# Banded attention on one core: scores ahead of the preceding values, the outputs' projection ahead of the inputs'

### What is the reference?

```python
# 8 batches of 512 tokens, width 128; 16 heads of 8 columns; window of 16 tokens to each side
def _L0_attn_b_ref(x, Wq, Wk, Wv, Wo, slopes):
    q = jnp.einsum('bsd,od->bso', x, Wq).reshape(B, S, H, dk)
    k = jnp.einsum('bsd,od->bso', x, Wk).reshape(B, S, H, dk)
    v = jnp.einsum('bsd,od->bso', x, Wv).reshape(B, S, H, dk)
    scores = jnp.einsum('bqhd,bkhd->bhqk', q, k) / jnp.sqrt(jnp.asarray(dk, x.dtype))
    scores = scores + slopes[None, :, None, None] * rel[None, None]
    scores = jnp.where(window_mask[None, None], scores, -jnp.inf)
    attn = jax.nn.softmax(scores, axis=-1)
    out = jnp.einsum('bhqk,bkhd->bqhd', attn, v).reshape(B, S, D)
    return jnp.einsum('bsd,od->bso', out, Wo)
...
    x = x + _L0_attn_b_ref(_layernorm(x, axis=-1), L0_attn_b_Wq, L0_attn_b_Wk, ...)
```

### What was edited?

TensorE's order is changed and nothing else. The scores of half 0 of batch b+1, which opened turn b+1, are computed at the end of turn b, in front of the values of half 0 of batch b. The scores of half 1 now stand in front of the values of the preceding half 1 and ahead of the transposes of the outputs' norm. The outputs' projection of batch b-1 stands in front of the projections of queries and keys of batch b+1.

```diff
--- before.py
+++ after.py
@@ -1068,8 +1068,10 @@
 
             node_to_tokens(0)
             for b in range(-1, B + 2):
+                if b == 0:
+                    windowed_scores(b, 0)
                 if live_b(b):
-                    windowed_scores(b, 0)
+                    windowed_scores(b, 1)
                 if live_b(b - 1):
                     windowed_values(b - 1, 1)
                 if live_b(b - 2):
@@ -1077,21 +1079,22 @@
                     at_least(pe, bv_out, min(b + 1, B))
                     at_least(pe, xo_out, b - 2)
                     to_width(xn_out, side_bank).then_inc(xo_full, 1)
-                if live_b(b):
-                    windowed_scores(b, 1)
                 if live_b(b - 1):
                     outputs_to_width(b - 1)
                 if live_b(b + 1):
                     pe.wait_ge(y_out, b + 2)
                     pe.wait_ge(bx_done, b + 2)
                     to_width(xn, misc).then_inc(xt_full, 1)
-                    project(b + 1)
                 if live_b(b - 1):
                     project_outputs(b - 1)
+                if live_b(b + 1):
+                    project(b + 1)
                 if live_b(b + 1):
                     project_values(b + 1)
                 if live_b(b + 2):
                     node_to_tokens(b + 2)
+                if live_b(b) and live_b(b + 1):
+                    windowed_scores(b + 1, 0)
                 if live_b(b):
                     windowed_values(b, 0)
```

### What does the profiler show before the change?

The page is one execution under the profiler, slowest core; times in us unless marked ns, Lnnn a source line. Parts: engine busy times, 40 slices in busy tenths (PEclk is TensorE's granted clock), DMA queues, the critical chain, the costliest instruction groups (busy, mean ns, idle before and its releaser), DMA issues.

```text
span 3267.0 us, 71002 instructions
## 1 busy us (share of the span) xinstructions
PE 2917.2 (89%) x20799; PEld 1440.6 (44%) x20799; DVE 2409.2 (74%) x4455; ACT 2090.1 (64%) x4155; POOL 1510.3 (46%) x1660
## 2 busy tenths in 40 slices
PE   6759999999999999995545489999999999999993
PEld 5534444444444444442334334444444444444431
DVE  4548888888888888881566478888888888888852
ACT  2317777777777777773455337777777777777770
POOL 2154555554444455532443254554444455555515
PEclk9969999999999999997566579999999999999996
DMA  3144555555555555541000154555555555555522
GB/s 101 46 110 112 127 126 126 123 126 123 125 121 123 122 123 126 127 94 44 12 28 25 34 136 116 128 126 121 126 121 121 122 123 123 127 126 124 124 70 69
DMA packets 257429, 344.98 MB, mean 106 GB/s; under 512 B 63642, under 2 KB 208558, under 8 KB 238894
## 3 DMA queue, kind: packets, MB, share of 16 engines
q1 hardware_dynamic: 257326, 343.62, 44.0%
HBM read 220.25 MB, written 87.30 MB: 94 GB/s over the span
## 4 chain that ended last, share of the span: by engine, by line
PE 82%; issue 6%; POOL 5%; DVE 3%; DMA 2%; ACT 1%; SPq 1%; POOLq 0%; ACTq 0%; DVEq 0%
PE bank L957 22%; PE bank L976 21%; PE bank L983 21%; PE bank L899 3%; PE bank L933 3%; PE bank L919 3%; PE bank L930 2%; PE bank L908 2%; PE bank L1020 1%; ACT pt L1159 1%; PE bank L1033 1%; POOL rstd L606 1%; DVE negm L1342 1%; POOL arena L698 1%; PE bank L1009 1%
## 5 line engine op out<-in xcount | busy, mean ns | idle before, releaser
L1342 DVE TENSOR_REDUCE negm<-bank 128x1 f32<-128x512 f32 x3072 | 1907.6, 684 | 439.3 <-PE bank L976 437.7
L1159 ACT ACTIVATE pt<-bank 128x512 f32<-128x512 f32 x3072 | 1667.0, 595 | 620.0 <-PE bank L983 579.3
L976 PE MATMUL bank<-arena 96*128 96x512 bf16 x3072 | 1179.5, 385 | 12.5 <-DMA arena<-parts_between 5.6
L983 PE MATMUL bank<-arena 99*128 99x512 bf16 x3072 | 1168.1, 381 | 11.0 <-ACT pt L1159 7.0
L957 PE MATMUL bank<-pt,va 128*32 128x512 f32 x6144 | 766.7, 603 | 0.0
L673 POOL TENSOR_TENSOR qparts<-qh,unit 128x512 bf16<-128x512 f32 x96 | 99.8, 1039 | 953.1 <-ACT qh L1168 953.0
L983 PEld LDWEIGHTS bank<-arena 99*128 99x128 bf16 x3072 | 297.1, 97 | 501.5 <-ACT pt L1159 381.7
L976 PEld LDWEIGHTS bank<-arena 96*128 96x128 bf16 x3072 | 300.0, 98 | 448.4 <-issue 305.6
L957 PEld LDWEIGHTS bank<-pt,va 128*32 128x32 f32 x6144 | 158.0, 109 | 290.8 <-issue 290.0
L686 POOL TENSOR_TENSOR o_low<-o_low,rcp_rows 128x512 f32<-128x512 f32 x96 | 123.0, 1281 | 132.7 <-DMA rcp_rows<-reciprocals_between 132.7
L899 PE MATMUL bank<-nodes,wqk 128*128 (+2 forms) x576 | 142.3, 332 | 41.2 <-DMA wqk<-projections 41.2
(11 more groups left out here) (162 smaller groups left out, 2770.1 us busy)
## 6 DMA issues: line engine op xcount, KB each, us to landing
arena<-parts_between SPq DMA_DIRECT2D x192, 384.0 KB, 5.5
arena<-parts_between SPq DMA_DIRECT2D x192, 256.0 KB, 5.7
parts_between<-qparts SPq DMA_DIRECT2D x96, 384.0 KB, 8.2
parts_between<-kparts SPq DMA_DIRECT2D x96, 384.0 KB, 2.5
xv<-nodes SPq DMA_DIRECT2D x102, 256.0 KB, 2.3
arena<-parts_between SPq DMA_DIRECT2D x192, 128.0 KB, 6.6
rcp_rows<-reciprocals_between SPq DMA_DIRECT2D x768, 32.0 KB, 1.8
wqk<-projections SPq DMA_DIRECT2D x96, 129.0 KB, 2.1
```

The source lines that it names most:

```text
L976: mm(s_ring[((r * H + h) * C + c) % S_BANKS][:, :], stack_q[r][0:ROWS, h, c * P:(c + 1) * P], stack_k[r][0:ROWS, h, :], start=True, stop=T ...
L983: mm(t_ring[c % T_BANKS][:, :], stack_k[tr_][0:ROWS + PARTS, th, c * P:(c + 1) * P], stack_q[tr_][0:ROWS + PARTS, th, :], start=True, stop ...
L1159: nc.scalar.activation(pt[:, keep(c, tr_, th), :], t_ring[c % T_BANKS][:, :], ACT.Exp, scale=float(DH) ** -0.5).then_inc(exp_done, 1)
L1342: nc.vector.tensor_reduce(out=negm[:, r, c, h:h + 1], in_=s_ring[((r * H + h) * C + c) % S_BANKS][:, :], op=ALU.max, axis=AX.X, negate=Tru ...
```

### How long did it take before?

| what | value |
|---|---|
| median of 3 runs | 3257.53 us (3254.02 to 3258.35) |
| the profiled execution | 3268.78 us, span 3267.0 us |
| PE busy over the span | 89% |
| DVE busy over the span | 74% |
| granted TensorE clock, mean | 0.929 |
| PE busy from 1600 to 1790 us | 97.44 us of 190, clock 0.64 |
| DVE busy there | 125.86 us |
| ACT busy there | 102.00 us |
| POOL busy there | 79.63 us |

### What did the forecast say?

Banded attention was taken as bound by a loop of waits between VectorE and TensorE, no engine full. Per turn 5 plus 1.5, less 1.2 and 1, gives 4.3 us; over seven turns 30 us, so 3227 us, range 3211 to 3244.

### What happened to the run time?

The kernel now needs 1.3% less time.

The changed kernel took 3212.0 us (median of 4 runs, 3209.94 to 3214.61) against 3256.16 us before (4 runs, 3254.02 to 3258.35). The ratio is 0.9865, 95% interval 0.9848 to 0.9882: 44 us or 1.35% faster. The forecast was 3227 us, range 3211 to 3244; the direction held and the time lies just inside the low end, but the gain was half as large again as the 30 us forecast.

What follows compares the result with a forecast made beforehand.

Steps and rivals of the forecast that it cites:

- The wait in front of half 1's scores: Banded attention, half 1: VectorE idles 5.60 us before scaling; scores put before the values fill it, 5 us a turn.
- The next half 0's scores in front of the values: End of a banded turn: scores come after the values in pieces, VectorE idling 4.13 us; in front they end 2 us earlier.
- half 0's wait: VectorE's wait before scaling half 0 in the banded attention: earlier scores and transposes return 1.5 us a turn.
- gaps would now fall in front of both scores: Part of the rival: gaps in TensorE's stream now delay both halves' scores; each turn then loses 1 us, 3265 us.
- The outputs' projection in front of the inputs': TensorE, banded turn: inputs' projections start about 1.2 us later, lengthening their chain; 1.2 us a turn deducted.
- VectorE's sum and its transposes of half 0 would be released earlier: Banded turn, half 0: outputs' projection ahead of the inputs' releases VectorE's transposes some 3 us earlier.
- A deduction of 1 us a turn: Banded attention: 1 us a turn taken off for turns where TensorE is quicker and the scores cheaper.
- The rival: Banded turns: later inputs' chain alone sets the turn, waits come back, 1 us lost each: 3265 us; chance of slower 0.03.

### Why was the prediction right in direction and too small?

The main cause of the 44 us: VectorE, the busiest engine of the banded attention, waited for scores that TensorE computed behind work whose result was wanted later. TensorE takes its work in program order, so in each of the seven turns before it stood idle for 8.1 to 9.7 us in front of the values of half 1. The profile names VectorE's transposes of the exponentials as the cause for one of these waits and nothing for the others, but in all seven the values began 0.1 to 0.4 us after those transposes ended. In one such turn VectorE had scaled half 0, and so freed the banks for half 1's scores, by 1710.25, and the values began at 1717.01: 6.8 us in which those scores could have run. With both groups of scores moved and nothing else, VectorE's wait for scores over seven turns fell from 54.4 to 5.2 us and the kernel took 3208.53 us against 3261.22 us. The Trainium skill, Perfetto Trace Analysis, section Tensor Engine Instruction (MATMUL, LD_WEIGHTS), says that TensorE's queue has a limited reorder: it can pull weight loads ahead of matmuls in flight. The trace agrees: in the 9.37 us in front of the values at 1717.01 no score matmul passed them, though the banks for the scores were free for 6.8 us of it.

Point by point, what the prediction said and what the runs showed:

- The wait in front of half 1's scores can be filled, 5 us a turn. Right in mechanism, oversized: moved alone they gave 27.9 us, 4.0 us for each of the seven half 1s that have earlier values in front (17 to 37 us in all by the interval). The stretch from the scaling of half 0 to that of half 1 was 14.4 to 18.3 us in six of the seven turns before and is 12.2 us in those turns with the move. VectorE works through all of it but 0.2 us (1.2 us in the first of the six), so this is close to its floor, and a turn with a quick TensorE had less to give. For the last batch the same stretch fell from 16.8 to 11.0 us.
- The next half 0's scores in front of the values end some 2 us earlier, and with the earlier transposes half 0's wait gives 1.5 us a turn. This is the term that was mis-sized most in proportion: the scores moved alone gave 17.5 us, 2.5 us a turn, and on top of half 1's move, by difference, 24.8. The prediction counted about the values' own time (12.0 us over the seven turns). With it went 8.2 us of gaps in TensorE's stream that had stood in front of the scores and 5.5 us of shorter scores, by the two traces, which lie further apart than the timed runs. That gaps would now fall in front of both scores was named as a danger; in one turn a gap of 1.72 us fell among the values instead, for which no engine was waiting.
- The outputs' projection in front of the inputs' costs 1.2 us a turn on the chain of the inputs. The number is about right: alone the move cost 7.2 us and in the whole change 7.6 us, 1.0 to 1.1 us a turn; beside the next half 0's scores it cost only 2.5 us. That VectorE's sum and its transposes of half 0 would be released earlier was right, but bought nothing: with both scores early, VectorE's 22.9 us less of waiting for that projection came back as 16.4 us of waiting for the node's transposes, which stand at the end of the inputs' chain, and 10.2 us of waiting for scores.
- A deduction of 1 us a turn for turns in which TensorE is quick was one too many. The runs that gave 27.9 and 17.5 us have such turns in them. The two moves of scores together gave 52.7 us, 7.3 us more than their sum, against 38.5 us by the prediction's terms without the outputs' projection. Part of it is seen: the early half 0's scores alone lengthened the stretch to half 1's scaling by 3.0 us over seven turns (107.9 against 104.9), and half 1's move brings that stretch to 83 us with or without them. For the rest no cause was found, and the intervals are wide enough to hold it. That the forecast of 3227 us came within 15 us owes something to this: a term too large stood beside one too small and a deduction too many.
- The rival, that the later inputs' chain alone sets the turn and everything comes back, did not come: a turn went from 35.0 us (it was taken as about 37) to 28.3. VectorE does wait longer for the end of that chain now (23.7 us for the node's transposes, 6.8 before).

A quicker TensorE is a small part of it. For the seven turns the mean granted clock rose from 0.63 to 0.67, between the two levels of 1.2 and 2.4 GHz (0.5 and 1.0), and TensorE's busy time fell from 133.10 to 125.62 us, of which a part is only that the window now ends before the last values (3584 instructions against 3684):

```profile
1567.00:1765.50 198.50, 125.62 (x3584) 100.79 (x3588) 153.23 (x414) 126.61 (x477) 104.61 (x82) 0.67 0.10 29
```

With half 1's scores alone moved, the busy time was 133.37 us, unchanged, and 27.9 us were saved all the same. With the next half 0's scores alone moved, the scores that VectorE waited for were 5.5 us shorter over seven turns, where the trace saved 24.2 us: in the turns before, 64 of them took 3.69 us at a granted clock of 0.50 and 2.01 us at 1.00, and more of them now ran at the higher level. Why the clock was higher there was not tested.

Why the outputs' projection costs as much as 7 us is open in part. In the traces of the two kernels with both groups of scores early, with it and without it, the seven turns differ by 2.4 us (197.4 against 195.0) while 5.7 us lie ahead of the first turn, where that move does nothing yet; two profiles of one and the same changed kernel differ by 4.0 us there (first scaling at 1567.02 and 1571.01). With the move alone, the seven turns were even 2.7 us shorter than in the trace before. Two pairs of timed runs say 7 us and a third 2.5; the traces place only a part of it, and the cause stays open.

### What carries over to other kernels?

On an engine that works in program order, ask of each piece who waits for it: a piece that the busiest engine needs next goes in front of one whose reader comes later, and above all in front of one that itself waits for the busiest engine. A wait that disappears is a gain only if the engine does not stop at its next wait: the outputs' projection took 23 us of waiting away and gave none of it back in time. Gaps in an engine's stream cost according to what stands behind them, so the piece with slack belongs last.

### What did the runs show of the hardware?

Not expected: TensorE's stream has gaps of up to 3.3 us, put down to "issue", inside runs of small matmuls between which the program has no wait. In the turn of the fifth batch, first before the change and then after it:

```profile
1701.38 1.52 PE L1033 MATMUL bank<-arena,nodes 128*32 128x36 f32 x128 [0.35 <-issue]
1702.83 0.90 PE L1020 MATMUL bank<-arena 32*128 32x64 f32 x24
1706.29 1.34 PE L1020 MATMUL bank<-arena 32*128 32x64 f32 x40 [2.57 <-issue]
```

```profile
1677.83 2.29 PE L1020 MATMUL bank<-arena 32*128 32x64 f32 x64
1680.05 0.98 PE L1033 MATMUL bank<-arena,nodes 128*32 128x36 f32 x88
1682.43 0.57 PE L1033 MATMUL bank<-arena,nodes 128*32 128x36 f32 x40 [1.40 <-issue]
```

The gap stands at the same place of the stream in both, behind 152 matmuls (128 and 24, 64 and 88). The change moved the scores past it. For the eighth batch the kernel after has gaps behind 35 and behind 163 matmuls, 128 apart. Whether a gap shows varies: some of these places have none in one kernel and up to 3.3 us in another.

The DMA packets of the traces say where to look. The queue of the kind "instruction" that runs along with them, over the seven turns before:

```profile
q8 instruction: 28, 0.46, 0.8%
```

These are 28 packets of 16384 bytes for 3684 matmuls, one for about 131. In the eight traces, all 59 gaps over 0.3 us inside a run of scores, values or values' projections, between about 1540 and 1860 us, end 1.2 to 1.6 us after such a packet has landed. The one before 1706.29 landed at 1704.83, the one before 1682.43 at 1680.92. So TensorE there waited, as far as traces can show it, for its own program to be loaded; no run varied this. A gap of 3.29 us in the values' projection of one turn after stood in front of the node's transposes, for which VectorE then waited 5.58 us.

The mean granted clock of whole turns lay between 0.56 and 0.75 before the change.
